# Softmax times values with the values stationary and a block of ones for the sums, in an eight-core attention kernel

## What was changed

Softmax times values: the value tile is the stationary side and the chunk of exponentials moves, giving the transposed result at once. A second pass over the same chunks, with a 128x128 block of ones as the stationary side, gives the sums on all partitions; it comes first. VectorE takes the reciprocal of 128x512 sums and multiplies. The transposes, their copies and `o_nm` are gone, and their PSUM bank 7 is a third bank for scores. `ob` has another layout.

```diff
+    ones = [at(f"ones{i}", [128, 128], BF16, 203264 + 256 * i) for i in range(2)]
+    rsum = at("rsum", [128, 512], F32, 204800)
...
+    SCORES = (3, 4, 7)
...
     def pe_attention(e, s):
-        for a, pair in pv_at(s):
...
-            for j in (2 * pair, 2 * pair + 1):
-                for m in range(9):
-                    mm = e.matmul(ps[:, 5 + pair, (j % 2) * 256:(j % 2) * 256 + 129], e_block(a, j + m, j),
-                                  value_tile(a, j + m), start=(m == 0), stop=(m == 8), skip_group_check=True)
+        for a, part in pv_at(s):
+
+            if part == 0:
+                e.wait_ge(ones_set, 2)
+                e.wait_ge(exped, 3 * a + 3)
+                e.wait_ge(masked, 2 * a + 2)
+                if a >= 1:
+                    e.wait_ge(recip, a)
+            else:
+                e.wait_ge(v_dma, 32 * (9 + a // 4))
+                if a >= 1:
+                    e.wait_ge(o_norm, a)
+            for c in range(9):
+                for kc, q0, q1, col in CHUNKS[c]:
+                    w = value_tile(a, kc) if part else ones[0 if 4 * (a % 2) + kc < 8 else 1][:]
+                    mm = e.matmul(ps[:, 6 - part, 128 * q0:128 * q1], w,
+                                  ebuf[:, (3 * a + c // 3) % 4, c % 3, col:col + 128 * (q1 - q0)],
+                                  start=(c == 0 and kc == 0), stop=(c == 8), skip_group_check=True)
             mm.then_inc(pv_mm, 1)
-        for a in tp_at(s):
...
-                mm = e.transpose(ps[:, 7].bitcast(BF16)[:, j * 128:j * 128 + 128], o_nm[:, j], ident[:])
...
             k = 9 * a + c
-            if k >= 2:
-                e.wait_ge(tanhed, k - 1)
+            if k >= 3:
+                e.wait_ge(tanhed, k - 2)
...
     def vec_attention(e, s):
...
+        for a, part in pv_at(s):
+            e.wait_ge(pv_mm, 2 * a + part + 1)
+            if part == 0:
+                if a >= 1:
+                    e.wait_ge(o_norm, a)
+                e.reciprocal(rsum[:], ps[:, 6]).then_inc(recip, 1)
+            else:
+                e.wait_ge(recip, a + 1)
+                out = ob[a // 4][:, (a // 2) % 2, 4 * (a % 2):4 * (a % 2) + 4].rearrange("a t c -> a (t c)")
+                e.tensor_tensor(out, ps[:, 5], rsum[:], ALU.mult).then_inc(o_norm, 1)
```

```diff
-            return ("V", "K", "Q")[(n - NA) % 3], (n - NA) // 3, 0, 4
+            return ("K", "V", "Q")[(n - NA) % 3], (n - NA) // 3, 0, 4
...
-        if (n, i) == (NA - 1, 6):
-            e.wait_ge(xo_sum, 4)
-            e.tensor_tensor(xo[3][:], xo[3][:], xo[0][:], ALU.subtract).then_inc(xo_sum, 1)
...
+        if n == NA - 1 and i in (1, 2):
+            vec_xo_half(e, 6, 3, 1, ALU.add, i - 1)
+        if n == NA - 1 and i in (4, 5):
+            e.wait_ge(xo_sum, i + 3)
+            vec_xo_half(e, 3, 3, 0, ALU.subtract, i - 4)
...
-        e.wait_ge(blk, (5, 6, 9, 12)[p])
+        e.wait_ge(blk_half, (5, 6, 9, 12)[p])
         e.wait_ge(xh_add, 3 * p + 3)
         e.tensor_tensor(x12, x12, x22, ALU.subtract).then_inc(xh_diff, 1)
+        e.wait_ge(blk, (5, 6, 9, 12)[p])
         e.tensor_tensor(x21, x21, x11, ALU.subtract).then_inc(xh_diff, 1)
...
+        for j in range(4):
+            role, o, par = OUTPUTS[j]
+            e.wait_ge(y_add, 28 + j + 1)
+            rows = y[512:1024, 1536 + 256 * o:1792 + 256 * o].rearrange("(t s p) c -> p t s c", p=128, s=2)
+            e.dma_start(out=rows[:, :, 1 - par], in_=rows2(xr[3], o, par)).then_inc(y_st[3], 16)
```

More of the change, by code:

```diff
@@ L73, in build_nc @@
     o_at = [94208] + [pair_at(i) + 4096 * j for i in range(4) for j in range(2)][:7]
-    ob = [at(f"o{g}", [128, 2, 2, 4, 128], BF16, o_at[g]) for g in range(8)]
+    ob = [at(f"o{g}", [128, 2, 8, 128], BF16, o_at[g]) for g in range(8)]
     xo = [at(f"xo{i}", [128, 8, 512], BF16, 98304 + 8192 * i) for i in range(7)]
@@ L91, in build_nc @@
     wrow = at("wrow", [128, D], BF16, 199168)
-    o_nm = at("o_nm", [128, 4, 128], BF16, 203264)
-    rcol = at("rcol", [128, 2, 2], F32, 204288)
+    ones = [at(f"ones{i}", [128, 128], BF16, 203264 + 256 * i) for i in range(2)]
+    rsum = at("rsum", [128, 512], F32, 204800)
     alphac = at("alphac", [128, 16], F32, 204320)
@@ L124, in build_nc @@
     x_out = sem("x_out")
+    blk_half = sem("blk_half")
     blk = sem("blk")
@@ L143, in build_nc @@
     o_norm = sem("o_norm")
-    o_tp = sem("o_tp")
-    o_out = sem("o_out")
     wrow_in = sem("wrow_in")
@@ L190, in f_array, with o_rows @@
         return fr[0][:, i] if fi % 2 == 0 else fr[1 + i // 2][:, i % 2]
+    def o_rows(g, s):
+        return ob[g][:].rearrange("a h (p s) c -> a s h p c", s=2)[:, s]
     def o_array(i, h):
         if i < 4:
-            block = ob[h // 2 + (4 if i in (1, 3) else 0)]
-            return block[:, 0 if i in (1, 2) else 1, h % 2].rearrange("a p c -> a (p c)")
-        return oc[i][:, h]
+            return o_rows(h // 2 + (4 if i in (1, 3) else 0), 0 if i in (1, 2) else 1)[:, h % 2]
+        return oc[i][:, h].rearrange("a (p c) -> a p c", p=4)
     def bank(n, role):
@@ L241, in pv_at @@
         return [(a, s - unit_base(a) - 6) for a in range(32) if s - unit_base(a) in (6, 7)]
-    def tp_at(s, delay=0):
-        return [a for a in range(32) if s - unit_base(a) == 8 + delay]
     CHUNKS = (((0, 0, 1, 0), (2, 0, 3, 128)), ((10, 2, 4, 0), (1, 0, 2, 256)), ((9, 1, 4, 0), (11, 3, 4, 384)),
               ((3, 0, 4, 0),), ((8, 0, 4, 0),), ((4, 0, 4, 0),), ((5, 0, 4, 0),), ((6, 0, 4, 0),), ((7, 0, 4, 0),))
[L250 to L255, removed]
     def key_tile(a, kc):
@@ L263, in value_tile @@
         kt = 4 * (a % 2) + kc
-        p, hh = a // 4, (a // 2) % 2
-        c = 143 * hh
-        return vh[p][:, kt, c:c + 129] if kt < 8 else vo[p % 2][:, kt - 8, c:c + 129]
+        p, c = a // 4, 144 * ((a // 2) % 2)
+        return vh[p][:, kt, c:c + 128] if kt < 8 else vo[p % 2][:, kt - 8, c:c + 128]
     XB = (0, 1, 2, 3, 4, 5, 6, 0, 5, 6, 4, 5, 6, 4, 6, 4)
@@ L296, in pe_block @@
             e.wait_ge(blk_out, b - 2)
-        for o in range(2):
-            for k in range(2):
+        for k in range(2):
+            for o in range(2):
                 for dk in range(8):
@@ L301, in pe_block @@
                                   xk[k][:, :, dk, 128 * p:128 * p + 128],
-                                  start=(k == 0 and dk == 0), stop=(k == 1 and dk == 7), skip_group_check=True)
-        mm.then_inc(blk, 1)
+                                  start=(k == 0 and o == 0 and dk == 0), stop=(k == 1 and dk == 7),
+                                  skip_group_check=True)
+            mm.then_inc(blk_half if k == 0 else blk, 1)
     def pe_product(e, n, i):
@@ L330, in pe_product @@
                     e.wait_ge(xh_add, 12)
-                    e.wait_ge(xh_diff, 8)
+                    e.wait_ge(xh_diff, 7)
+            if n == 0 and i == 1:
+                e.wait_ge(xh_diff, 8)
             if i >= 2:
@@ L334, in pe_product @@
             if n == NA and i < 2:
-                e.wait_ge(xo_sum, 3 if i == 0 else 5)
+                e.wait_ge(xo_sum, 6 if i == 0 else 10)
             rows = xh if n < NA else xo
@@ L353, in pe_product @@
             for dk in range(8):
-                rows = xo[ib][:, dk] if what == "F" else o_array(ib, dk)
+                rows = xo[ib][:, dk].rearrange("a (p c) -> a p c", p=4) if what == "F" else o_array(ib, dk)
                 mm = e.matmul(ps[:, bank(n, role), (p - lo) * 256:(p - lo) * 256 + 256],
-                              rows[:, p * 128:p * 128 + 128], f_array(g, ia)[:, dk],
+                              rows[:, p], f_array(g, ia)[:, dk],
                               start=(first and dk == 0 and p == lo), stop=(dk == 7), skip_group_check=True)
@@ L360, in pe_attention @@
     def pe_attention(e, s):
-        for a, pair in pv_at(s):
-            if pair == 0:
-                e.wait_ge(v_dma, 32 * (9 + a // 4))
-                e.wait_ge(ones_set, 10)
+        for a, part in pv_at(s):
+            if part == 0:
+                e.wait_ge(ones_set, 2)
                 e.wait_ge(exped, 3 * a + 3)
                 e.wait_ge(masked, 2 * a + 2)
-            if a >= 1:
-                e.wait_ge(o_norm, 2 * (a - 1) + pair + 1)
-            for j in (2 * pair, 2 * pair + 1):
-                for m in range(9):
-                    mm = e.matmul(ps[:, 5 + pair, (j % 2) * 256:(j % 2) * 256 + 129], e_block(a, j + m, j),
-                                  value_tile(a, j + m), start=(m == 0), stop=(m == 8), skip_group_check=True)
-            mm.then_inc(pv_mm, 1)
-        for a in tp_at(s):
[L375 to L378, removed]
-                mm = e.transpose(ps[:, 7].bitcast(BF16)[:, j * 128:j * 128 + 128], o_nm[:, j], ident[:])
-            mm.then_inc(o_tp, 1)
+                if a >= 1:
[10 more added lines that the diff above has]
+                                  start=(c == 0 and kc == 0), stop=(c == 8), skip_group_check=True)
+            mm.then_inc(pv_mm, 1)
         for a, c in chunks_at(s):
             k = 9 * a + c
```

(78 more changed lines are left out.)

## The computation

```python
xn = layernorm(x)                                  # x: 8192 x 2048
q, k, v = heads(xn @ Wq.T), heads(xn @ Wk.T), heads(xn @ Wv.T)   # 16 heads of 128
scores = 30 * tanh(q @ k.T / sqrt(128) / 30)       # softcap
allowed = (j <= i) & (i - j < 1024)                # window
p = softmax(where(allowed, scores, -inf))
s = concat(p @ v) @ Wo.T
bw = where(w >= 0, 1, -1) * mean(abs(w), axis=1)   # binarized weight
g = silu(xn @ bw.T + bias)
y = x + s * g
```

## Where the time went without the edit

| | |
|---|---|
| time, median of 3 runs | 943.15 us (lowest 942.37) |
| profiled execution | 941.32 us; span of its slowest core 939.4 us |
| TensorE matmul (PE) busy | 857.3 us, 91% |
| TensorE weight load (PEld) busy | 541.9 us, 58% |
| VectorE (DVE) busy | 635.4 us, 68% |
| ScalarE (ACT) busy | 459.1 us, 49% |
| 450 to 600 us: PE, DVE, ACT busy | 144.7, 92.1, 113.1 us; granted clock 1.00 |
| 700 to 740 us: PE, DVE busy | 39.0, 31.4 us |
| 740 to 800 us: PE, DVE busy | 53.1, 52.9 us |
| chain that ended last, by engine | PE 75%, DVE 7%, DMA 6%, issue 6%, ACT 4% |
| VectorE, 512 columns out of PSUM (line 673) | 0.69 us each |
| last store of `y` | issued at 932.0 us; 10.5 us median to landing |

### Profiler output for the unedited kernel

The page is one execution under the profiler, slowest core; times in us unless marked ns, Lnnn a source line. Parts: engine busy times, 40 slices in busy tenths (PEclk is TensorE's granted clock), DMA queues, the critical chain, the costliest instruction groups (busy, mean ns, idle before and its releaser), DMA issues.

```text
span 939.4 us, 18064 instructions; the slowest of 8 cores (932.4 to 939.4 us)
## 1 busy us (share of the span) xinstructions
PE 857.3 (91%) x6091; PEld 541.9 (58%) x6168; DVE 635.4 (68%) x1040; ACT 459.1 (49%) x602; POOL 137.3 (15%) x156
## 2 busy tenths in 40 slices
PE   1788999999889999999999999999999997879995
PEld 1676444444434455555555555555578886758884
DVE  2565777757846666666766655554676799988874
ACT  4552345421102886867778786787777711110000
POOL 2000000000000000000000000000014343434443
PEclk9899999999989999999999999999999999999998
DMA  8994866846678553765466345329252352677862
GB/s 223 247 233 92 172 142 136 140 61 108 107 108 143 108 104 68 113 112 91 74 104 117 68 75 107 69 46 155 49 104 56 72 110 51 151 182 199 200 207 90
DMA packets 56727, 112.55 MB, mean 120 GB/s; under 512 B 36032, under 2 KB 36160, under 8 KB 47424
## 3 DMA queue, kind: packets, MB, share of 16 engines
q0 software_dynamic: 12672, 83.89, 47.5%
q1 hardware_dynamic: 43968, 27.51, 11.9%
HBM read 161.71 MB, written 8.40 MB: 181 GB/s over the span
## 4 chain that ended last, share of the span: by engine, by line
PE 75%; DVE 7%; DMA 6%; issue 6%; ACT 4%; POOL 1%; DVEq 0%; POOLq 0%; SPq 0%; ACTq 0%
PE ps L338 41%; PE ps L355 14%; PE ps L390 7%; PE ps L371 6%; PE ps L300 4%; DMA wrow<-wfr 2%; DMA xb<-xs 2%; ACT tbuf L492 2%; DMA vh<-vt 2%; ACT ebuf L498 1%; PE ps L283 1%; PE ps L379 1%; DVE w1buf L676 1%; DVE o L661 1%; DVE fs L632 0%
## 5 line engine op out<-in xcount | busy, mean ns | idle before, releaser
L492 ACT ACTIVATE tbuf<-ps 128x512 f32<-128x512 f32 x288 | 161.5, 598 | 72.2 <-PE ps L390 64.5
L338 PE MATMUL ps<-xo,raw 128*128 128x512 bf16 x745 | 179.6, 382 | 6.8 <-ACT vt L477 3.6
L498 ACT ACTIVATE ebuf<-tbuf 128x1536 bf16<-128x1536 f32 x96 | 142.4, 1483 | 9.3 <-ACT tbuf L492 0.7
L338 PE MATMUL ps<-xo,wsum 128*128 128x512 bf16 x567 | 134.8, 381 | 1.5 <-DVE wsum L604 0.5
L338 PEld LDWEIGHTS ps<-xo,raw 128*128 128x128 bf16 x768 | 74.4, 98 | 90.5 <-issue 9.4
L472 ACT ACTIVATE wbuf<-ps 128x512 f32<-128x512 f32 x53 | 31.6, 596 | 163.6 <-PE ps L355 92.8
L338 PEld LDWEIGHTS ps<-xo,wsum 128*128 128x128 bf16 x576 | 56.0, 98 | 64.2 <-issue 3.7
L673 DVE TENSOR_TENSOR wbuf<-ps,wbuf 128x512 f32<-128x512 f32 x53 | 36.5, 689 | 57.4 <-PE ps L338 51.3
L676 DVE TENSOR_TENSOR w1buf<-ps,wbuf 128x512 f32<-128x512 f32 x53 | 36.5, 690 | 35.1 <-PE ps L338 26.5
L679 DVE TENSOR_TENSOR wbuf<-wbuf,ps 128x512 f32<-128x512 f32 x53 | 36.4, 687 | 34.1 <-PE ps L338 22.2
L925 POOL TENSOR_TENSOR g<-z,bias 128x512 bf16<-128x512 f32 x32 | 47.3, 1482 | 73.4 <-DVE z L721 73.3
(11 more groups left out here) (132 smaller groups left out, 1388.4 us busy)
## 6 DMA issues: line engine op xcount, KB each, us to landing
xb<-xs POOLq DMA_DIRECT2D x16, 1024.0 KB, 10.9
raw<-wv POOLq DMA_DIRECT2D x16, 1024.0 KB, 10.7
raw<-wk POOLq DMA_DIRECT2D x16, 1024.0 KB, 10.4
wrow<-wfr POOLq DMA_DIRECT2D x16, 512.0 KB, 12.0
raw<-wq POOLq DMA_DIRECT2D x8, 1024.0 KB, 10.2
xr<-xs SPq DMA_DIRECT2D x8, 1024.0 KB, 9.0
y<-xr SPq DMA_DIRECT2D x8, 1024.0 KB, 10.5
fr<-wf POOLq DMA_DIRECT2D x4, 1024.0 KB, 10.8
```

The source lines that it names most:

```text
L338: mm = e.matmul(acc(n, role), w_array(wi, ia)[:, dk], rows[ib][:, dk, lo * 128:hi * 128], start=(first and dk == 0), stop=(dk == 7), skip_ ...
L492: e.activation(tbuf[:, c % 3], ps[:, 3 + k % 2], AF.Tanh, scale=float(SCALE / CAP)).then_inc(tanhed, 1)
L498: e.activation(ebuf[:, (3 * a + t) % 4], tbuf[:], AF.Exp, scale=float(CAP)).then_inc(exped, 1)
```

## On the chip

The edit cost 2.6% of the run time.

The changed kernel takes 967.81 us, against 943.15 us for the kernel before in the same comparison: ratio 1.0257, 95% interval 1.0236 to 1.0277. It is 24 us slower. The slowest core of the profiled execution spans 966.2 us (before 939.4).

A forecast was written before the change was run, and what follows sets the result against it. TensorE, busy 97% of the attention stretch, was taken as the bound; 943 + 47 for columns - 15 for savings + 2 for VectorE = 977 us. It predicted 976 us, range 960 to 992.

The forecast's parts named there:

- Added columns: Attention units on TensorE: streaming nine 512-column chunks twice adds about 1.5 us a unit, 47 us over 32.
- a third score bank and longer gaps between scores: TensorE's waits for tanh in the attention stretch: these should save some 5 of the 8.9 us lost.
- the strongest way to no loss: Whole kernel: all tanh wait and 20 us of other waits vanish, added columns cost only 41 us; about 955 us.
- The 3.6 us wait at the change to the own rows: TensorE's wait at the change to own rows: the key-value order takes away its 3.6 us.
- the 2.4 and 2.3 us waits for operand sums: TensorE's waits for sums: halved sums take away most of 2.3 and 2.4 us.
- The smaller last stores: End of the kernel: smaller last stores save perhaps 4 us of the 8 us after the last addition.
- The reciprocal: VectorE, 512 elements from PSUM: at least 0.7 us, maybe several times that, mostly hidden; 2 us added for units 28 to 31.

## Review

### Why the prediction was right, and where its terms were off

The main cause of the 24 us loss (943.15 to 967.81 us, ratio 1.0257) is that the change about doubles the columns that TensorE must stream for softmax times values, in the stretch from the first scores to the last products with values, where TensorE was already busy 97% of the time. Before, an attention unit (a head and 512 queries) needed 36 products of 129 columns and four transposes; after, it streams nine chunks of 512 columns twice, 1.95 us each time. With the old products put back and all else of the change kept, the kernel took 927.43 us, 39 us less by the two ratios. With the pass over the ones alone cut to one chunk in nine it took 914.09 us, 52 us less by the ratios, though VectorE did all it did before. That kernel, which leaves out most of the sums, is faster than both: it is the second pass that loses, not the exchange of the operands. A cheaper way to the sums was not tried.

- Added columns were put at 47 us. They measured 46 to 48 us: this stretch is 445.5 us with the old products and 493.9 us with the new ones on the same two score banks, and over the whole profile TensorE is busy 858.4 and 904.4 us. The price came from rows of the kernel before: score matmuls of the same shapes took 0.43 us for 1024 columns, and the passes ran at just that rate. The clock stayed at its 2.4 GHz level in this stretch in both kernels (granted clock 1.00), so it gives and takes nothing there.
- That a third score bank and longer gaps between scores would save 5 of the 8.9 us of waits for tanh was too little. All of it goes: the kernel after shows no such wait, and with two banks again 8.1 us of waits and some 10 us of the time come back. Longer gaps alone do not do it. The 8.1 us of waits are most of what the bank is worth; where the remaining 2 us lie was not traced. Of the strongest way to no loss that the prediction named, this part came true; columns at 41 us and 20 us of other waits gone did not.
- The 3.6 us wait at the change to the own rows was to vanish with keys ahead of values, and the 2.4 and 2.3 us waits for operand sums mostly with them, about 6 us in all. The first fell to 0.9 us on the slowest core, the others are gone. But the stage ahead of the first scores gains more: over the eight cores the first scores start at a median of 288.3 us instead of 300.5, and of 286.1 with the old products kept, 12 and 14 us earlier. Five of these lie ahead of the first product of the projections (80.3 instead of 85.4 us), where the prediction counted only the 2.4 us wait and put nothing on the blocks that were moved there. TensorE's clock may have a part in it: from 50 to 60 us all eight cores of the kernel before were granted 0.83, between its levels of 1.2 and 2.4 GHz, with TensorE busy 7.1 to 9.6 of the ten us, and all eight of the changed kernel 1.00, busy 9.4 to 10.0. The missing 0.17 of ten us would make 1.7 us, an estimate. Which of the moved blocks and sums did how much was not tried apart.
- The smaller last stores were given 4 us, and this step failed: no gain can be measured. With one store the changed kernel took 966.06 us. The step took the 8 us after the last addition for the store's, but the last 1 MB lands in 4.2 us, and the span ends 7.5 us after GpSimd's last addition with one store as with four. The profile before had shown it: its chain ends in GpSimd's queue, not in a transfer, and its last store, too, landed in 4.2 us. What fills the 7.5 us stays open.
- The reciprocal was put at 0.7 us or several times that, mostly hidden, with 2 us for it. It is 3.36 us, 107 us of VectorE in all, and no cost of it can be measured: with a copy of 0.69 us in its place the kernel took 966.52 us. Both ratios are known to about 2 us, so a cost as small as the 2 us is not excluded. VectorE is busy 110 of 150 us in the middle of the stretch, and the operations that TensorE needs from it come out in time, as the waits in that stretch show none for VectorE.

In sum: 46 to 48 for the columns, 10 to 11 back by the third bank, 12 to 14 back ahead of the first scores, nothing that can be measured for reciprocal and stores: 21 to 26 us, against 24 measured and 33 forecast. The direction rested on one term that was right; the gains were 15 us where some 24 came, in other places than said. That the forecast came as near as 9 us is in part luck: the 4 us that the stores did not give stand against gains of the bank and of the first stage that were put some 6 us too low each.

### What to carry to other kernels

Where TensorE is full, compare two ways of writing a product by the columns that move, not by the number of instructions: a sum taken by a block of ones costs a whole second pass (1.95 us a unit here), where one more column in the other operand costs 1 in 129. Before a term is given to a last store or any other tail, look at what the chain ends with. Waits that a full engine spends on a partner, here 8 to 9 us for tanh, can be had back by one more PSUM bank, without moving any arithmetic; here that was shown beside the longer passes, not in the kernel before.

### What the runs showed of the hardware that was not expected

- A reciprocal of 128x512 f32 out of PSUM takes 3.36 us, a copy of the same block 0.69 us: 4.9 times. Before, one of 128x2 took 0.16 us. The Trainium skill ("VectorE: DVE Perf Modes", "First, the fixed hardware budget") says that VectorE's reciprocal is an iterative divide with a repeat count of 8. The trace shows the price, the factor of 4.9, and not how the engine computes it.
- The span ends 7.5 us after GpSimd's last addition in the profiles with four stores and with one, although the one store of 1 MB lands 4.2 us after its issue, and the four of 256 KB in a median of 2.1 us.
